# Attention: the multiply by the inverted softmax sums on GpSimd instead of VectorE

## What was changed

The method that inverted and multiplied is split in two. `invert` stays on VectorE: for chunk 1 of the unit before it moves from step 4 to step 3, for chunk 0 it stays in step 7. `normalise` takes its engine as an argument: it runs on GpSimd, behind the mask of the step where there is one, in step 4 for chunk 1 of the unit before and in step 7 for chunk 0. For chunk 1 of the last unit, which falls in the feed-forward part, both run on VectorE as before.

```diff
-    def normalise(self, dve, u, c):
+    def invert(self, dve, u, c):
         if u.i < 0:
             return
-        nc = self.nc
+        dve.wait_ge(self.out_turned, 2 * u.i + c + 1)
+        rows = self.out_t[:].rearrange("p (b e) -> p b e", e=SQUARE)
+        self.nc.vector.reciprocal(self.recip[:, c], rows[:, :, DK]).then_inc(self.recip_done, 1)
+
+    def normalise(self, eng, marker, multiply, u, c):
+        if u.i < 0:
+            return
         k = 2 * u.i + c
-        dve.wait_ge(self.out_turned, k + 1)
-        wait(dve, self.heads_stored[c], 16 * GROUP * u.i)
+        eng.wait_ge(self.recip_done, k + 1)
+        wait(eng, self.heads_stored[c], 16 * GROUP * u.i)
+        stand(eng, marker)
         rows = self.out_t[:].rearrange("p (b e) -> p b e", e=SQUARE)
-        nc.vector.reciprocal(self.recip[:, c], rows[:, :, DK]).then_inc(self.recip_done, 1)
-        dve.wait_ge(self.recip_done, k + 1)
-        nc.vector.tensor_tensor(self.heads_out[:, c], rows[:, :, :DK],
-                                self.recip[:, c].unsqueeze(2).to_broadcast([P, BLOCK // SQUARE, DK]),
-                                ALU.mult).then_inc(self.normed, 1)
+        multiply(self.heads_out[:, c], rows[:, :, :DK],
+                 self.recip[:, c].unsqueeze(2).to_broadcast([P, BLOCK // SQUARE, DK]), ALU.mult).then_inc(self.normed, 1)
...
 VectorE, in each step s
-                    if s == 4:
-                        f.normalise(dve, u.ahead(-1), 1)
+                    if s == 3:
+                        f.invert(dve, u.ahead(-1), 1)
...
                     if s == 7:
-                        f.normalise(dve, u, 0)
+                        f.invert(dve, u, 0)
...
 GpSimd, in each step s
                     if s in DIAGONAL:
                         drop_later_keys(u, s)
+                    if s == 4:
+                        f.normalise(pool, pool_stood, nc.gpsimd.tensor_tensor, u.ahead(-1), 1)
+                    if s == 7:
+                        f.normalise(pool, pool_stood, nc.gpsimd.tensor_tensor, u, 0)
...
             f.turn_out(dve, Unit.number(UNITS - 1), 1)
-            f.normalise(dve, Unit.number(UNITS - 1), 1)
+            f.invert(dve, Unit.number(UNITS - 1), 1)
+            f.normalise(dve, dve_stood, nc.vector.tensor_tensor, Unit.number(UNITS - 1), 1)
```

## The program it belongs to

```python
logits = jnp.einsum('bhnd,bhmd->bhnm', Q, K) * scale
logits = jnp.where(causal, logits, -jnp.inf)
probs = jax.nn.softmax(logits, axis=-1)
attn = jnp.einsum('bhnm,bhmd->bhnd', probs, V)
```

## Where the time went without the edit

| | us |
|---|---|
| median of the runs | 949.31 |
| profiled execution, own time | 949.26 |
| its span | 947.5 |
| TensorE busy | 921.5 (97%) |
| VectorE busy | 747.2 (79%) |
| ScalarE busy | 471.3 (50%) |
| GpSimd busy | 369.1 (39%) |
| GpSimd masks L1224, 128 of them: busy | 81.7 |
| GpSimd idle ahead of these masks, ended by ScalarE's exponentials | 296.2 |
| first and last multiply L734 start | 124.3 and 560.1 |

### One profiled run, no edit

How to read it: one execution, slowest core, us unless ns; L and a number is a source line. 1 busy time by engine, 2 the same in 40 slices (tenths; PEclk the granted TensorE clock), 3 DMA queues, 4 the chain that set the end, 5 groups by cost and what they waited for, 6 DMA issues and landing times. The chain is left out here.

```text
span 947.5 us, 19419 instructions
## 1 busy us (share of the span) xinstructions
PE 921.5 (97%) x6196; PEld 550.3 (58%) x6196; DVE 747.2 (79%) x1844; ACT 471.3 (50%) x655; POOL 369.1 (39%) x490
## 2 busy tenths in 40 slices
PE   9999899999999999999999988999999999999996
PEld 5556433343343333343333357888887999948996
DVE  5889899999999999999998457777777466676564
ACT  2453467667766676766766652222222223363321
POOL 8996332221222232233233321444447243333344
PEclk9999999999999999999999999999999999999999
DMA  8798444456655475664461057733326232223321
GB/s 310 189 250 229 68 57 58 52 79 86 100 71 80 58 108 79 105 91 65 102 95 12 2 140 197 259 91 92 90 75 228 81 87 82 63 62 91 82 68 45
DMA packets 174816, 98.99 MB, mean 104 GB/s; under 512 B 132480, under 2 KB 161408, under 8 KB 171520
## 3 DMA queue, kind: packets, MB, share of 16 engines
q1 hardware_dynamic: 161344, 71.85, 40.1%
q10 hardware_dynamic: 8576, 12.58, 3.9%
q0 software_dynamic: 4800, 13.38, 3.9%
HBM read 65.05 MB, written 32.31 MB: 103 GB/s over the span
## 5 line engine op out<-in xcount | busy, mean ns | idle before, releaser
L1143 ACT ACTIVATE probs<-scores_ps 128x1024 f32<-128x1024 f32 (+3 forms) x384 | 289.7, 807 | 113.0 <-PE scores_ps L1084 110.1
L308 DVE TENSOR_REDUCE maxima<-max_ps 128x1 f32<-128x512 f32 (+2 forms) x352 | 227.3, 682 | 24.7 <-PE max_ps L266 18.6
L266 PE MATMUL max_ps<-k_stack,q_stack 96*128 96x512 bf16 (+3 forms) x768 | 221.4, 329 | 4.0 <-DVE maxima L303 1.1
L1224 POOL TENSOR_SCALAR_AFFINE_SELECT probs<-probs 128x512 f32<-128x512 f32 x128 | 81.7, 638 | 297.0 <-ACT probs L1143 296.2
L1084 PE MATMUL scores_ps<-q_stack,k_stack 99*128 99x512 bf16 (+3 forms) x768 | 182.7, 327 | 2.9 <-ACT probs L1143 1.3
L1104 PE MATMUL out_ps<-probs,v_ones 128*32 128x512 f32 (+3 forms) x1536 | 163.9, 498 | 3.5 <-POOL probs L1224 3.0
L266 PEld LDWEIGHTS max_ps<-k_stack,q_stack 96*128 96x128 bf16 x768 | 73.9, 96 | 156.6 <-DVE maxima L308 60.6
L303 DVE CUSTOM_DVE_ANT_0 masked_out<-max_ps,mask_wide 128x384 bf16<-128x384 f32 (+1 forms) x256 | 149.7, 621 | 10.0 <-PE max_ps L266 5.5
L1618 ACT ACTIVATE silu<-gate_ps 128x512 f32<-128x512 f32 x68 | 40.7, 598 | 184.5 <-PE gate_ps L1519 111.9
L1084 PEld LDWEIGHTS scores_ps<-q_stack,k_stack 99*128 99x128 bf16 x768 | 66.9, 98 | 65.3 <-ACT probs L1143 15.5
L1990 POOL DMA_INDIRECT out<-out_t,target_i x36 | 45.3, 1257 | 88.9 <-DVE out_t L1920 88.9
(11 more groups left out here) (220 smaller groups left out, 1342.9 us busy)
## 6 DMA issues: line engine op xcount, KB each, us to landing
k_stack<-k_parts SPq DMA_DIRECT2D x96, 128.0 KB, 4.3
q_stack<-q_parts SPq DMA_DIRECT2D x96, 128.0 KB, 7.1
q_parts<-parts SPq DMA_DIRECT2D x32, 192.0 KB, 3.3
k_parts<-parts SPq DMA_DIRECT2D x32, 192.0 KB, 3.2
sums_in<-expert_sums SPq DMA_DIRECT2D x31, 136.0 KB
heads_rows<-heads_out SPq DMA_DIRECT2D x128, 32.0 KB, 1.9
res<-in_x SPq DMA_DIRECT2D x8, 512.0 KB, 5.5
heads_in<-heads_rows SPq DMA_DIRECT2D x64, 64.0 KB, 4.3
```

Source lines behind the costliest of these rows:

```text
L266: last = nc.tensor.matmul(part, self.q_stack[:ROWS, u.slot, h0 + k, t * P:(t + 1) * P], self.k_stack[:ROWS, u.slot, h0 + k, chunk * BLOCK: ...
L308: nc.vector.tensor_reduce(self.maxima[:, u.slot, chunk, h0:h0 + heads, t], self.bank("piece", u.i, n)[:, :heads * keys].rearrange("p (h k) ...
L1143: nc.scalar.activation(probs[:, s % RING, 2 * pair:2 * pair + 2, n0:], scores_ps[:, pair, :, n0:], ACT.Exp).then_inc(exp_done, 1)
L1224: nc.gpsimd.affine_select(out=tile, in_=tile, compare_op=ALU.is_ge, fill=0.0, base=0, pattern=[[0, GROUP], [1, P]], channel_multiplier=-1) ...
```

## Measured

About level: a run takes 0.4% less time than it did.

The changed kernel takes 944.64 us (median of 6 runs, 944.51 to 946.43) against 948.39 us before (6 runs beside them): 3.75 us less, a ratio of 0.996 with a 95% interval of 0.9949 to 0.997. The forecast was 945.5 us. The profiled execution took 944.73 us with a span of 943.0 us.

A forecast was written before the change was run, and what follows sets the result against it. TensorE was taken as the limit before and after the change. Ending its hold saves 16 x 0.26 = 4.2 us; with some given back, 3.8 us less gives 945.5 us, range 942.5 to 949.0.

The forecast's parts named there:

- A hold of 0.26 us in step 7, read from starts: Where VectorE multiplies for chunk 0, TensorE's next maximum matmul starts at 321.22 instead of 320.96; the whole hold should go.
- The multiply costs VectorE 0.34 us there: In chunk 0's invert-and-multiply step, VectorE's next masked maximum starts 0.34 us after the multiply began; the change removes this.
- 16 units x 0.26 = 4.2 us: Over the attention, the TensorE hold ends once in each of 16 units, saving 4.2 us in all.
- Nothing to 0.1 us a unit for chunk 1: Chunk 1's multiply stands where TensorE is hardly held, so moving it saves nothing to 0.1 us a unit.
- Some is given back: Some savings may go to other waits, place not named, so the forecast was 3.8 us less.
- The way to a slower kernel, both engines slowing each other in SBUF: GpSimd's chunk 0 multiply doubles a 0.68 us VectorE reduction: net 0.34 us x 16, 954.7 us; slower given 0.08.
- 0.73 us for GpSimd's multiply: GpSimd gets 31 multiplies of the shape that took it 0.73 us for an elementwise subtraction.

## Afterwards

### Why the prediction was right

The main cause of the 3.75 us is that VectorE no longer multiplies in step 7 of a unit, just ahead of the masked maximum that frees the PSUM bank for which TensorE waits. That hold was worth 0.25 us in each of 14 units, 3.5 us. With the chunk 0 multiply alone moved to GpSimd the kernel took 944.7 us against 949.24, at the same mean granted clock of 0.995; with chunk 1's alone, 949.0. With both multiplies on VectorE as before, but chunk 0's two steps later, the step in question was shorter by the same 0.25 us (and two later ones 0.14 us longer) and the kernel took 946.18 us: what ends the hold is the order of VectorE's work, more than the engine that multiplies.

- **A hold of 0.26 us in step 7, read from starts.** Right. From the four short score matmuls to the next maximum matmul it was 0.48 us and became 0.23 us, and the step was 0.25 us shorter on average of 12 units. A full TensorE row (49.81 of 50 us) did not show it.
- **The multiply costs VectorE 0.34 us there.** Low. The masked maximum starts 0.17 us behind the inversion's start instead of 0.63 us: 0.46 us, since the multiply's wait for the inversion went as well. It did not matter, as the gain ends where TensorE's own work begins: leaving out the inversion too changed the step by less than 0.01 us.
- **16 units x 0.26 = 4.2 us.** About right as a sum, from other terms. The hold was in 14 units, not 16: in the last two the step was not shortened. The first 14 units gained 4.1 us by the starts of the products with V: 3.5 us from this hold, 0.5 us from chunk 1's place, and 0.1 us because one unit of the kernel before happened to be longer. The 15th gained 2.2 us in another way.
- **Nothing to 0.1 us a unit for chunk 1.** Right: 0.036 us a unit in the trace, 0.5 us over the attention, and a ratio of 0.9994 (0.9984 to 1.0004) for it alone.
- **Some is given back.** The prediction took 0.4 us off for other waits without naming where. One place is the last unit, which took 0.33 us longer than before. It did so in each of the three kernels with chunk 1's multiply on GpSimd (0.33, 0.33 and 0.43 us), and by at most 0.01 us in the two with chunk 1 as before and chunk 0's multiply on GpSimd or two steps later; by which wait, no run here shows. Between the profiled executions the first product with V came 0.87 us later than before, in a projection that is the same code, and 0.45 us earlier than before with chunk 1's multiply alone on GpSimd: I take that for variation. In the feed-forward part the lead fell from 5.4 us, at the turn of the heads at 574.7 us (580.0 before), to 4.5 us at the end, in two places of 0.36 us among others. Why these came isn't settled.
- **Not foreseen: the last units.** VectorE reached the turn of the heads 0.55 us earlier, and the output-projection matmuls behind it ran at a granted clock of 1.00 instead of 0.83 over 10 us; eight of them took 2.00 us instead of 3.31 us, and the next stretch of TensorE's work, up to the second eight, 1.23 instead of 1.50 us. That makes 2.1 of the 2.2 us, 1.6 of them the clock. That forecast and median lie within 0.9 us owes something to unforeseen terms cancelling: 6.0 us were gained in the units of the profiled pair, and 1.5 us were gone again by the end.
- **The way to a slower kernel, both engines slowing each other in SBUF.** It did not come in the hold, but it exists. The masked maximum took 0.69 us beside GpSimd's multiply as without it. VectorE's multiply, however, took 0.86 instead of 0.42 us in step 9 beside GpSimd's copy of V, and one GpSimd multiply, begun in the last unit while VectorE subtracted two SBUF tiles, took 1.58 instead of 0.62 us. The Trainium skill, "SBUF — State Buffer", section "Who interferes with whom", says that a VectorE instruction with two SBUF inputs contends with a GpSimd instruction that reads SBUF, and that one with at most one SBUF input, outside the modes that use two ports, does not. The traces agree: the maximum reads PSUM and one SBUF tile and kept its 0.69 us; the multiply reads two SBUF tiles and doubled.
- **0.73 us for GpSimd's multiply.** Somewhat high: 0.62 us in 30 of 31 cases, between two masks, and the mask behind it started no later after its exponentials than before (0.17 us).

### What to carry to other kernels

Where the limiting engine's row looks full, compare the starts of its instructions with its own rate: a hold of a quarter microsecond that comes back in each unit is a gain that the sum of busy time hides. The remedy is to take work out from ahead of the instruction that frees the buffer; another place in the same engine's order may do as well as another engine. Here it gave 0.12 us a unit instead of 0.26 us, because the multiply, with two SBUF inputs, fell beside GpSimd's copy and doubled; that it gives all where nothing is beside it, no run here shows. Before delaying a producer follow its consumer's queue: with the same multiply in step 10 the kernel took 21.4 us more than before, and with it in step 9 3.1 us less, because from step 10 on its store, which stands ahead of an urgent transfer in SyncE's order, came so late that TensorE waited for that transfer.

### What the runs showed of the hardware

- VectorE's 128x256 fp32 multiply of two SBUF tiles: 0.42 us alone, 0.86 us when GpSimd's 0.61 us copy in SBUF had begun 0.03 us before it.
- GpSimd took 0.62 us for the same multiply, 1.46 times VectorE's 0.425 us. The Trainium skill, "GPSIMD Engine Reference", section "Performance versus the Vector engine", has 1.96 for an add of 2048 elements; at 256 the gap measured here is smaller.
- GpSimd's multiply took 1.58 us where it began 0.32 us into a 1.42 us VectorE subtraction of two 128x1024 SBUF tiles.
- The granted clock over the 10 us from the start of the first output-projection matmuls was 0.83 in both kernels that multiply for chunk 0 on VectorE in step 7 (TensorE was busy 8.36 and 8.32 us of the 10 us ahead of them), and 1.00 in the six others (8.91 to 8.97 us). Full is 2.4 GHz; the 0.83 is 3.41 us at the lower level, 1.2 GHz, and the rest at full. In four of the six it fell at other times: with chunk 0 alone on GpSimd at 553.1 and 570.1 us, without the inversion at 568.0 us, with the multiply in step 10 four times from 368 to 594 us, and in step 11 in every unit. No run here set the clock apart from the rest, so the cause of these falls is not shown.
